# A graph attention layer on one core: edge choice by bit patterns, a table stored less one, a score bound carried with the row, one reciprocal per tile and a zero row for empty places

### Which function is being tuned?

```python
# N = 6144 nodes, 512 features, 8 heads of 64; adj is symmetric with ones on its diagonal and a share
# of 0.00065 drawn before it was made symmetric
def _layernorm(x, axis=-1, eps=1e-5):
    m = jnp.mean(x, axis=axis, keepdims=True)
    v = jnp.var(x, axis=axis, keepdims=True)
    return (x - m) / jnp.sqrt(v + eps)

def _L0_gnn_ref(x, adj, W, a1, a2):
    h = jnp.einsum('ni,hif->hnf', x, W)
    s1 = jnp.einsum('hnf,hf->hn', h, a1)
    s2 = jnp.einsum('hnf,hf->hn', h, a2)
    scores = jax.nn.leaky_relu(s1[:, :, None] + s2[:, None, :], negative_slope=0.2)
    scores = jnp.where(adj[None] > 0, scores, -9000000000000000.0)
    att = jax.nn.softmax(scores, axis=-1)
    out = jnp.einsum('hnm,hmf->hnf', att, h)
    out = jnp.transpose(out, (1, 0, 2)).reshape(N, 8 * 64)
    return jax.nn.elu(out)

h = jnp.maximum(_layernorm(x, axis=-1), 0.0)
x = x + _L0_gnn_ref(h, adj, W, a1, a2)
```

### What was edited?

The distances to the middle of a row's edges, from ScalarE, and their comparison are replaced by two operations of VectorE: edge number less the row's first edge, in half precision, and a comparison of its bit pattern, read as an unsigned 16-bit integer, with that of the row's degree; negative numbers have larger patterns. The bound of a row's score is computed once for all rows and expanded to the edges beside s1, so two operations per tile go and the expanded rows have 169 columns in place of 161. The stored features are less one, so that the sum is less one: the last addition on ScalarE goes, and the exponential adds the one by its bias. The denominators are inverted straight from PSUM and their test is done once at the end. The table gets a row 6144 of zeros, written at the start; an empty place now gathers it, and the clears of the buffers go. Between the stages the order is new: the maximum of s2 and the bound come first, then the split into halves, and the expansion and index of the first tile after them.

```diff
-    XW = SLOTS + H + 1
+    XW = SLOTS + 1 + 2 * H
+    S1 = SLOTS + 1
+    TOP = S1 + H
...
-    table = nc.dram_tensor("node_table", [N, ROW], F32, kind="Internal").ap()
+    table = nc.dram_tensor("node_table", [N + 1, ROW], F32, kind="Internal").ap()
...
+            nc.gpsimd.memset(row_sb[0:1, 0, :], 0.0).then_inc(zeroed, 1)
+            pool.wait_ge(zeroed, 1)
+            pool.dma_start(table[N:N + 1, :], row_sb[0:1, 0, :]).then_inc(zero_stored, 16)
...
-                if not has(-3) and has(0):
-
-                    pool.wait_ge(mask_done, t + 1)
-                    nc.gpsimd.memset(gath[r % 3], 0.0).then_inc(gath_zeroed, 1)
             each_tile(pool, store_row, 1)
-
-            pool.wait_ge(gath_zeroed, 3)
+            pool.wait_ge(mask_done, T)
...
-                        bounds_check=N - 1, oob_is_err=False).then_inc(gathered[r % 3], 16)
+                        bounds_check=N, oob_is_err=False).then_inc(gathered[r % 3], 16)
...
-            def distances(t, r, used):
-
-                if used:
-                    act.wait_ge(pick_done, t - 1)
-                nc.scalar.activation(off[:, r % 2, :], edge_no[:], ACT.Abs,
-                                     bias=neg_middle[:, bass.ds(t, 1)]).then_inc(off_done, 1)
-
...
-                    nc.scalar.copy(row_sb[:, to, 0:HF].rearrange("p (s w) -> p s w", s=2),
-                                   h_ps[b][:, :, 0:HALF]).then_inc(h_copied, 1)
+                    nc.scalar.activation(row_sb[:, to, 0:HF].rearrange("p (s w) -> p s w", s=2),
+                                         h_ps[b][:, :, 0:HALF], ACT.Identity, bias=minus1[:]).then_inc(h_copied, 1)
...
-                        act.wait_ge(res_done, t - 3)
-                    nc.scalar.activation(exp_att[:, r % 2, :], att[:, r % 2, :], ACT.Exp).then_inc(exp_done, 1)
-                if has(3):
-                    b = (r + 1) % 2
-                    act.wait_ge(res_done, t - 2)
-                    if has(5):
-                        act.wait_ge(out_stored[b], landed(i, r, 5, 2))
-                    nc.scalar.activation(out_sb[:, b, :], res[:, b, :], ACT.Identity,
-                                         bias=minus1[:]).then_inc(out_done, 1)
-            each_tile(act, edge_step, 3)
+                        act.wait_ge(out_done, t - 3)
+                    nc.scalar.activation(exp_att[:, r % 2, :], att[:, r % 2, :], ACT.Exp,
+                                         bias=ones_f[:, 0:1]).then_inc(exp_done, 1)
+            each_tile(act, edge_step, 2)
...
-                nc.vector.tensor_scalar(reach[:, t0:t1], degree[:, t0:t1], 0.5, -0.25, ALU.mult,
-                                        ALU.add).then_inc(prep_step, 1)
-                prepped[0] += 1
-                link(nc.vector.scalar_tensor_tensor(out=neg_middle[:, t0:t1], in0=degree[:, t0:t1], scalar=-0.5,
-                                                    in1=first_edge[:, t0:t1], op0=ALU.mult, op1=ALU.subtract))
-                link(nc.vector.tensor_scalar(neg_middle[:, t0:t1], neg_middle[:, t0:t1], 0.5, None, ALU.add))
-                dve.sem_inc(middle_ready, 1)
+                link(nc.vector.tensor_copy(degree_h[:, t0:t1], degree[:, t0:t1]))
+                link(nc.vector.tensor_copy(reach[:, t0:t1], degree_h[:, t0:t1].bitcast(U16)))
 
             def choose(t, r, used):
 
-                dve.wait_ge(off_done, t + 1)
+                nc.vector.tensor_scalar(off[:], edge_no[:], first_edge[:, bass.ds(t, 1)], None,
+                                        ALU.subtract).then_inc(step, 1)
+                settle(1)
                 if used:
                     dve.wait_ge(expanded, t - 1)
-                nc.vector.tensor_scalar(pick[r % 2], off[:, r % 2, :], reach[:, bass.ds(t, 1)], None,
-                                        ALU.is_le).then_inc(pick_done, 1)
+                nc.vector.tensor_scalar(pick[r % 2], off[:].bitcast(U16), reach[:, bass.ds(t, 1)], None,
+                                        ALU.is_lt).then_inc(pick_done, 1)
...
-                    split(0, UNROLL)
...
-                    s1_e = row_of[b][:, :, P + SLOTS + 1:EXPW]
+                    s1_e, top_e = row_of[b][:, :, P + S1:P + TOP], row_of[b][:, :, P + TOP:EXPW]
                     nc.vector.tensor_tensor(z[:], s1_e, gath[b][:, 0:CHUNKS, HF:ROW], ALU.add).then_inc(step, 1)
-                    nc.vector.tensor_tensor(zmax[:], s1_e, s2_max[:, None, :].broadcast_to([P, CHUNKS, H]),
-                                            ALU.add).then_inc(step, 1)
-                    dve.wait_ge(step, 2)
+                    dve.wait_ge(step, 1)
                     nc.vector.scalar_tensor_tensor(out=zl[:], in0=z[:], scalar=ALPHA, in1=z[:], op0=ALU.mult,
                                                    op1=ALU.max).then_inc(step, 1)
-                    nc.vector.scalar_tensor_tensor(out=zml[:], in0=zmax[:], scalar=ALPHA, in1=zmax[:], op0=ALU.mult,
-                                                   op1=ALU.max).then_inc(step, 1)
-                    settle(4)
+                    settle(2)
                     if has(3):
                         dve.wait_ge(prob_copied, t - 2)
-                    nc.vector.tensor_tensor(score[:, (r - 1) % 2], zl[:], zml[:], ALU.subtract).then_inc(score_done, 1)
+                    nc.vector.tensor_tensor(score[:, (r - 1) % 2], zl[:], top_e, ALU.subtract).then_inc(score_done, 1)
...
-                    nc.vector.tensor_scalar(den_ok[:, bass.ds(t - 2, 1), :], den_ps[:, None, :], TINY, None,
-                                            ALU.is_ge).then_inc(step, 1)
-                    nc.vector.tensor_scalar(den[:], den_ps, TINY, None, ALU.max).then_inc(step, 1)
-                    dve.wait_ge(step, 2)
-                    nc.vector.reciprocal(rden[:], den[:]).then_inc(step, 1)
-                    settle(3)
+                    nc.vector.reciprocal(rden[:, bass.ds(t - 2, 1), :], den_ps[:, None, :]).then_inc(step, 1)
+                    settle(1)
...
-                        dve.wait_ge(out_done, t - 4)
-                    nc.vector.scalar_tensor_tensor(out=res[:, b, :], in0=att[:, b, :], scalar=0.0, in1=res1[:],
-                                                   op0=ALU.max, op1=ALU.add).then_inc(res_done, 1)
-
-            select(0, 0, None)
-            choose(1, 1, False)
+                        dve.wait_ge(out_stored[b], landed(i, r, 5, 2))
+                    nc.vector.scalar_tensor_tensor(out=out_sb[:, b, :], in0=att[:, b, :], scalar=-1.0, in1=res1[:],
+                                                   op0=ALU.max, op1=ALU.add).then_inc(out_done, 1)
+
+            dve.wait_ge(prep_pe, 2)
+            link(nc.vector.tensor_reduce(s2_max1[:], bank[4][0:H, 0:P], AX_X, ALU.max))
+            link(nc.vector.tensor_scalar(s2_diag[:], ident[0:H, 0:H], s2_max1[:], None, ALU.mult))
+            prep_count["diagonal"] = prepped[0]
             dve.wait_ge(listed, T // PAIR)
             link(nc.vector.tensor_copy(degree_b[:, EARLY:T], degree[:, EARLY:T]))
-            assert prepped[0] == DEGREE_READY[1]
+            prep_count["late degrees"] = prepped[0]
+            dve.wait_ge(prep_pe, 3)
+            link(nc.vector.tensor_copy(s2_max[:], bank[6][:, 0:H]))
+
+            s1_own, top_own = values[:, :, S1:TOP], values[:, :, TOP:XW]
+            dve.wait_ge(h_copied, T)
+            link(nc.vector.tensor_tensor(own_top[:], s1_own, s2_max[:, None, :].broadcast_to([P, T, H]), ALU.add))
+            link(nc.vector.scalar_tensor_tensor(out=top_own, in0=own_top[:], scalar=ALPHA, in1=own_top[:],
+                                                op0=ALU.mult, op1=ALU.max))
+            split(0, UNROLL)
+            choose(1, 1, False)
+            dve.wait_ge(prep_pe, 4)
+            place(EARLY, T, bank[5][:, 0:T - EARLY])
             choose(2, 2, True)
-            dve.wait_ge(prep_pe, 3)
-            place(EARLY, T, bank[5][:, 0:T - EARLY])
-            dve.wait_ge(h_copied, T)
+            select(0, 0, None)
             split(UNROLL, T)
...
-            s1_own = values[:, :, SLOTS + 1:XW]
-            nc.vector.tensor_tensor(own_z[:], s2_own[:], s1_own, ALU.add).then_inc(prep_step, 1)
-            prepped[0] += 1
-            link(nc.vector.tensor_tensor(own_top[:], s1_own, s2_max[:, None, :].broadcast_to([P, T, H]), ALU.add))
-            nc.vector.scalar_tensor_tensor(out=own_zl[:], in0=own_z[:], scalar=ALPHA, in1=own_z[:], op0=ALU.mult,
-                                           op1=ALU.max).then_inc(prep_step, 1)
-            prepped[0] += 1
-            link(nc.vector.scalar_tensor_tensor(out=own_topl[:], in0=own_top[:], scalar=ALPHA, in1=own_top[:],
-                                                op0=ALU.mult, op1=ALU.max))
-            nc.vector.tensor_tensor(own_z[:], own_zl[:], own_topl[:], ALU.subtract).then_inc(own_score_done, 1)
+            link(nc.vector.tensor_tensor(own_z[:], s2_own[:], s1_own, ALU.add))
```

(93 more changed lines are left out.)

8 lines of the change are left out of this document (removed).

### What did one profiled run look like?

How to read it: one execution, slowest core, us unless ns; L and a number is a source line. 1 busy time by engine, 2 the same in 40 slices (tenths; PEclk the granted TensorE clock), 3 DMA queues, 4 the chain that set the end, 5 groups by cost and what they waited for, 6 DMA issues and landing times.

```text
span 1072.4 us, 19158 instructions
## 1 busy us (share of the span) xinstructions
PE 815.4 (76%) x5385; PEld 644.2 (60%) x5385; DVE 819.1 (76%) x2299; ACT 838.6 (78%) x1923; POOL 489.1 (46%) x504
## 2 busy tenths in 40 slices
PE   0677776777677677628989879898889899888884
PEld 0455444444445445426777767787778777777773
DVE  5588888888888888875777677777877787777764
ACT  0988888888888888636888778887879788878873
POOL 1000000000000000547777777777777777777770
PEclk9998889888988988858999999999989989999997
DMA  9899999999999999346788788878887787788871
GB/s 312 342 414 417 415 416 417 417 417 417 416 416 417 417 416 417 151 140 194 231 246 247 237 247 259 244 238 240 254 231 248 242 252 247 242 250 244 244 236 60
DMA packets 95941, 319.18 MB, mean 298 GB/s; under 512 B 18651, under 2 KB 18651, under 8 KB 95904
## 3 DMA queue, kind: packets, MB, share of 16 engines
q1 hardware_dynamic: 57504, 202.92, 49.0%
q0 software_dynamic: 38400, 115.83, 35.8%
HBM read 305.33 MB, written 25.36 MB: 308 GB/s over the span
## 4 chain that ended last, share of the span: by engine, by line
issue 29%; DMA 26%; POOL 23%; DVE 10%; ACT 5%; PE 3%; SPq 1%; POOLq 1%; ACTq 0%; DVEq 0%
POOL adj_sb L409 23%; DMA adj_sb<-in_adj 22%; DMA adj_sb<-node_table,index 3%; DVE adj_sb L780 2%; ACT mask L461 2%; ACT hn L450 1%; PE psum L1065 1%; DMA x_sb<-in_x 1%; PE psum L1067 1%; ACT row_sb L477 1%; DMA a_sb<-in_L_gnn_a 1%; ACT hn_t L466 1%; POOLq L409 1%; DVE hn L573 1%; DVE w_sb L577 1%
## 5 line engine op out<-in xcount | busy, mean ns | idle before, releaser
L409 POOL DMA_INDIRECT adj_sb<-node_table,index x432 | 444.8, 1030 | 144.6 <-issue 132.3
L1065 PE MATMUL psum<-adj_sb,mask 128*128 128x256 f32 x864 | 276.8, 403 | 73.3 <-DVE adj_sb L780 73.2
L461 ACT ACTIVATE mask<-adj_sb 128x6144 bf16<-128x6144 int32 x48 | 255.6, 5325 | 59.0 <-DMA adj_sb<-in_adj 58.9
L495 ACT ACTIVATE adj_sb<-adj_sb 128x64 f32<-128x64 f32 x1152 | 285.2, 336 | 1.6
L1067 PE MATMUL psum<-adj_sb,mask 128*128 128x264 f32 x864 | 273.8, 400 | 0.0
L1065 PEld LDWEIGHTS psum<-adj_sb,mask 128*128 128x128 f32 x864 | 165.1, 199 | 113.9 <-DVE adj_sb L780 60.8
L993 PE MATMUL psum<-w_sb,hn_t 128*128 128x264 f32 x768 | 218.1, 445 | 0.0
L391 POOL DMA_DIRECT2D node_table<-row_sb x48 | 26.2, 546 | 410.8 <-ACT row_sb L477 410.8
L780 DVE TENSOR_TENSOR adj_sb<-adj_sb,psum 128x1024 f32<-128x1024 f32 x144 | 192.8, 1394 | 16.1 <-ACT psum L507 16.1
L993 PEld LDWEIGHTS psum<-w_sb,hn_t 128*128 128x128 f32 x768 | 166.3, 223 | 59.7 <-issue 25.1
L1067 PEld LDWEIGHTS psum<-adj_sb,mask 128*128 128x128 f32 x864 | 171.6, 199 | 25.5
(11 more groups left out here) (149 smaller groups left out, 1293.3 us busy)
## 6 DMA issues: line engine op xcount, KB each, us to landing
adj_sb<-in_adj SPq DMA_DIRECT2D x48, 3072.0 KB, 18.3
x_sb<-in_x SPq DMA_DIRECT2D x96, 256.0 KB, 10.6
node_table<-row_sb POOLq DMA_DIRECT2D x48, 260.0 KB, 6.1
adj_sb<-node_table SPq DMA_DIRECT2D x48, 256.0 KB, 4.3
out<-out_sb SPq DMA_DIRECT2D x48, 256.0 KB, 3.7
adj_sb<-node_table,index POOLq DMA_INDIRECT x432
w_sb<-in_L_gnn_W SPq DMA_DIRECT2D x8, 128.0 KB, 3.5
a_sb<-in_L_gnn_a SPq DMA_DIRECT2D x2, 256.0 KB, 6.5
```

What stands on the lines that cost most here:

```text
L409: nc.gpsimd.indirect_dma_start(gath[r % 3][:, c, :], None, table, bass.IndirectOffsetOnAxis(index[:, r % 2, c:c + 1], 0), bounds_check=N - ...
L461: nc.scalar.activation(mask[:, r % 2, :], adj_sb[:, r % 3, :], ACT.Relu, accum_out=adj_sum[:, bass.ds(t, 1)]).then_inc(mask_done, 1)
L495: last = nc.scalar.mul(piece, piece, gath[b][:, c, HF + head:HF + head + 1])
L1065: nc.tensor.matmul(to[:, 0, 0:HALF], one_hot, gath[b][:, c, 0:HALF], start=(c == 0), stop=(c == OWN))
```

### What were the times without the change?

| what | before |
|---|---|
| median of 3 runs | 1071.3 us (1070.1 to 1075.57) |
| the profiled execution | 1074.05 us, span 1072.4 us |
| busy: PE, DVE, ACT, POOL | 815.4, 819.1, 838.6, 489.1 us |
| L409 POOL, the gathers, x432 | 444.8 us busy, mean 1030 ns; idle before 144.6 us |
| L420 ACT, distances of the edges (128x1152), x48 | mean 1244 ns |
| L725 DVE, the one-hot comparison (128x1152), x43 from 500 us on | mean 537 ns |
| L532 ACT, the last addition (128x512), x48 | mean 712 ns |
| share of DMA from 60 to 100 us, from 700 to 800 us | 1.02, 0.81 |
| granted clock of TensorE, the same two stretches | 0.91, 0.97 |

### What happened to the run time?

Change in run time: +1.4%.

| kernel | median, us | ratio to before, 95% interval |
|---|---|---|
| before | 1071.1 (1070.1 to 1075.6, 4 runs) | |
| changed | 1086.1 (1082.7 to 1093.6, 4 runs) | 1.0141 [1.0078, 1.0205] |

The change made the kernel slower by 1.4%. The profiled execution of the changed kernel took 1088.6 us with a span of 1087.0 us, 14.6 us more than the span of before. Here are lines of its page, the span, the busy times and the DMA queue of the gathers and row stores, and the last line is that queue's before.

A forecast was written before the change was run, and what follows sets the result against it. GpSimd's gathers were taken to bound the second half, adjacency loads the first. With the start of the second stage at zero and the tail losing 1 to 2 us, the sum was about -1 us: 1070 us, range 1057 to 1098 us.

The forecast's parts named there:

- GpSimd's gathers set the pace: Second half: nine row gathers per tile, 998 ns median plus about 0.30 us gap, 12.0 us a tile, 579 us for 48.
- relieving ScalarE gives nothing: Second half: ScalarE loses distances (1.24 us a tile) and the last addition (0.71 us), but GpSimd does not wait for it.
- the start of the second stage: Between stages: first gather some 4 us later, the 3.41 us wait for the second index closes; counted as zero.
- The stalls of VectorE: Between stages: two stalls of about 3 us go with the clears on GpSimd.
- the tail: End of the kernel: loses about 1 to 2 us of small operations.
- the empty places put a tile's landing back: Second half: about a tenth more rows, nearly all in the ninth gather; rows complete about one gather, 1.3 us, later.
- what the index has to spare: Second half: an index has 1 to 1.5 us to spare; the change eats about that, and the gathers keep the pace.
- slower would mean landings over 2 us later: Second half: slow reads of one row make the landing-to-index loop the limit, about 1095 us; slower had chance 0.33.

### Why was the prediction wrong?

The main cause: the index of the next tile came too late for GpSimd, with 9.5 us of waits where there had been none. With the index put ahead of VectorE's two passes over the edge places, and nothing else altered, the waits fell to 0.5 us and the changed kernel came to 1.0033 times the kernel before (1077.9 us) in place of 1.0141 (1086.1 us).

The index came late mostly because the rows of a tile's empty places are all read from one row of the table at the tile's end. With the ninth gather, which holds these reads, issued first in its tile, and nothing else altered, 2.1 us of waits were left and the ratio was 1.0030 (1078.5 us). So about four fifths of the loss go with that order; what part the one row has in it is less sure. In the kernel before, without a zero row, the same order alone gained 0.5%, but by shorter gathers and not by waits. And with the empty places skipped again in the changed kernel, which put two small operations back ahead of the index, 1.0076 and 3.0 us of waits stayed.

In what follows, landing is the mean time from the end of a tile's last gather to the first use of its rows, work that from there to the end of the next index but one, and the two together are the loop; "the zero row alone" is the kernel before with nothing but the zero row added, so that empty places are transferred.

- **That GpSimd's gathers set the pace, and that relieving ScalarE gives nothing.** Right. ScalarE lost 70 us of busy time, the median gather stayed at 998 ns, and the stretch of the gathers grew by 11 us.

- **That the start of the second stage comes out at about zero.** Right: the first gather 2.1 us later, the wait of 3.1 us ahead of the second tile gone. The stalls of VectorE went with the clears, as read: two operations that took 3.20 and 2.90 us before, and about as long in every other kernel with the clears, took 0.19 us in those without.

- **That the tail would lose 1 to 2 us.** Wrong: from the last gather to the end it grew by 1.3 us. The last rows were used 4.7 us after their gather, 3.8 us before. Over all the kernels here this end takes 24.2 to 28.9 us, so 1.3 us say little.

- **That the empty places put a tile's landing back by about one gather, 1.3 us.** Nearly the right size, 1.17 us (2.29 to 3.46), with the wrong reason for half of it. In the kernel before, a full gather at the end of a tile puts the landing back by 0.56 us. The rest comes from reading one row some 120 times: with the zero row alone the landing was 3.62 us, with as many bytes from 128 rows it was 2.92 us. The same 12 MB issued at the beginning of a tile cost nothing (0.9934 of the time before; that order without them 0.9951).

- **That this eats what the index has to spare, so that the gathers keep the pace.** This is the step that failed, in two terms. The first is that only the landing was charged to the loop. VectorE's extra pass over 1152 places lies ahead of the index too, and the work from landing to index grew from 7.58 to 7.95 us; of the four small operations that went (the prediction counted five) only two run ahead of the index, and they did not make up for it. Landing and work together are 1.54 us. The second is that the spare time was read from one tile, as 1 to 1.5 us, and misread there. The gather that starts at 803.84 us and ends at 804.97 was taken for the ninth of its tile and is the eighth; counted from the first, nine to a tile, these two are the ninth of that tile and the first that used the index of 815.53 us, in the kernel before:

```profile
805.27 1.00 POOL L409 DMA_INDIRECT adj_sb<-node_table,index  x1 [0.30 <-DVE index L742]
...
818.48 1.00 POOL L409 DMA_INDIRECT adj_sb<-node_table,index  x1 [0.30 <-issue]
```

So the rows were used 1.7 us after the ninth gather and not 3.0, and that index was 2.95 us early. Over the tiles of the trace the index came 2.44 us ahead of the first gather on average, but only 1.05 us at the least, and about 0.9 us is the shortest time from an index to its gather. So on average 1.54 us could just be spared, near the 1 to 1.5 us by luck, and in the worst tile 0.15 us. In the changed kernel the index was under 1 us ahead in 15 of 44 tiles, where before it was in none, and the waits came to 9.5 us. They fall on every second tile over long stretches, since an index hangs on the rows of two tiles earlier.

- **That a late index costs only its wait.** This was left out. 11 of the 15 first gathers behind such a wait took 1.40 to 1.46 us in place of 1.00. They run beside VectorE's two residual operations, and all 11 ended within 0.05 us of the second of these (in one tile the gather at 998.28 us and the operation at 998.24). So it is not the lateness by itself: with the zero row alone all 15 gathers behind such a wait took 0.99 to 1.00 us. The gathers grew by 4.6 us in sum; from the third tile on the first gathers alone grew by 5.7 us, and others became a little shorter.

- **That slower would mean landings over 2 us later, a loop that is the limit and some 1095 us.** The mechanism was the right one. A landing only 1.17 us later, with work 0.37 us longer, was enough, and with the zero row alone 1.33 us without more work brought 8.8 us of waits in its trace. The price was smaller, 1086 us.

That the transfers became the limit is out, since putting the index ahead of the two passes, with the same transfers, brought 1.0033. The zero row alone cost 0.5% (the 8.8 us of waits are those of its longest run), the bit-pattern comparison alone, put into the kernel before, 0.3%, with 0.6 us of waits; together with the rest of the change it was 1.4%. That the two alone sum to less than the whole would fit a loop whose spare time the one leaves to the other, but no run had these two without the others, so this is not shown. Of the 0.3% that stays with the ninth gather first or with the index put ahead, the traces show longer gathers (2.8 and 3.2 us) and a later end after the last gather (0.9 and 1.8 us); which parts of the change make these was not taken apart.

### What carries over to other kernels?

An engine that is never seen waiting has spare time in front of it that differs by tile: before putting work or transfers into the loop that feeds it, add up the whole loop, from landing to the next index, and look at the least spare time, not at one pass. An empty place that moves nothing also lets its tile land earlier (2.29 us here, against 2.85 where a full gather comes last); where it must be filled, read many different rows (2.92 us, against 3.62 from one), or put those gathers at the front of their group. And the order of work within one engine is a lever by itself: what the paced engine waits for goes ahead of what is needed later.

### What was not expected of the hardware?

- About 120 reads of one 2080-byte row of HBM by one indirect transfer landed 0.7 us later than reads of 128 different rows (3.62 against 2.92 us after the gather's end, to the first use). The other kernels agree: 3.46 and 3.37 us where such reads come last, 2.85 to 2.93 where a full gather of other rows does. Skipped places take no less time to issue: the median ninth gather was 999 ns before and 998 ns with the places filled.

- Putting the nearly empty gather first made the kernel before faster by 0.5% (0.9951 [0.9923, 0.9979]) although its rows landed 0.56 us later. The gathers were 4.3 us shorter in sum, and those over 1.08 us fell from 57 to 40; why they met fewer delays was not settled.

- Gathers are held up by some of VectorE's operations. Of 66 gathers over 1.08 us in the changed kernel, none ran beside the scaling of the sums, which reads PSUM, and none beside the weighing of the rows, which takes its factors from PSUM; all ran beside the residual operations or the selection of an index, and 34 of the 51 gathers beside the last residual operation, with both inputs in SBUF, were that long. The Trainium skill, SBUF — State Buffer, section "Who interferes with whom", says that a VectorE instruction with two SBUF inputs contends with a GpSimd instruction that reads SBUF. The trace agrees: 24 of these 34 ended within 0.05 us of that operation's end (998.28 and 998.24 us, 984.05 and 984.10 us), and the other ten, which started while it ran, ended 0.87 to 0.88 us after it. Other operations do it too: with the index put ahead, 12 gathers that started during the comparison of the bit patterns, which has one large input, took 1.09 to 1.21 us and ended 0.87 to 0.88 us after it.
